# Weighing the first block's values one slot later in a three-stage attention kernel

### What does this kernel compute?

```python
scores = einsum('bhqd,bhkd->bhqk', q, k) / sqrt(16)
scores = where(mask, scores, -1e9)      # stage 2: blocked where the mask is 1
prob = softmax(scores, axis=-1)
out = einsum('bhqk,bhkd->bhqd', prob, v)
out = out.transpose(0, 2, 1, 3).reshape(b, lq, d)
stage 0, 1:  x = x + out @ Wo + bo
stage 1:     x = x + relu(x @ W1 + b1) @ W2 + b2
stage 2:     x = layernorm(out @ Wo + x) * gamma + beta
```

### What does the change do?

The weighing of block 0 moves from slot 8 to slot 9 of the step. In the last unit alone the taking of its sums moves from slot 9 to slot 10; in all other units it stays in slot 11.

```diff
     "act_max_hi": (8, 0), "dve_max_lo": (9, 1), "pe_turn_max": (10, 3), "act_take_max": (10, 3),
-    "pe_weigh": (8, 0), "act_take_sums": (11, 1),
+    "pe_weigh": (9, 0), "act_take_sums": (11, 1),
...
-    ... "act_last_sums": 9, ...
+    ... "act_last_sums": 10, ...
```

More of the change, by code:

```diff
@@ L56 @@
     "act_max_hi": (8, 0), "dve_max_lo": (9, 1), "pe_turn_max": (10, 3), "act_take_max": (10, 3),
-    "pe_weigh": (8, 0), "act_take_sums": (11, 1),
+    "pe_weigh": (9, 0), "act_take_sums": (11, 1),
     "pool_bias": 1, "pool_hand_over": 14, "pool_bias_t": 14, "pe_count": 3, "dve_some": 3,
     "pe_q": (4, 4), "dve_take_q": 4, "act_part_q": 5, "pool_lo_q": 6, "pe_k": (5, 5), "act_take_k": 6, "act_part_k": (7, 6, 6), "pool_lo_k": 8,
-    "pe_fill_v": (4, 5), "act_load_ffn": 14, "act_last_sums": 9, "pe_last_residual": 9, "pe_last_sums": 12, "dve_last_normalise": 12, "pe_last_ctx": 13, "pe_last_weigh": 12,
+    "pe_fill_v": (4, 5), "act_load_ffn": 14, "act_last_sums": 10, "pe_last_residual": 9, "pe_last_sums": 12, "dve_last_normalise": 12, "pe_last_ctx": 13, "pe_last_weigh": 12,
     "act_k_first": (13, 4), "act_turn_joint": (2, 8), "pe_v": ((12, 14), (12, 13), (12, 14)), "act_take_v": 1, "act_x_hi": 14, "pool_x_lo": 14,
```

### Where does the old version spend its time?

One profiled execution on the slowest core, in us unless ns is written; L12 is line 12 of the kernel. 1 busy time (PEld: TensorE's weight loads), 2 busy tenths in 40 slices (PEclk: granted clock), 3 DMA queues, 4 the chain that ended last, 5 costly groups with the idle time before them and its releaser, 6 DMA issues.

```text
span 677.6 us, 16763 instructions
## 1 busy us (share of the span) xinstructions
PE 652.2 (96%) x5376; PEld 554.1 (82%) x5376; DVE 388.3 (57%) x1052; ACT 447.7 (66%) x956; POOL 247.4 (37%) x265
## 2 busy tenths in 40 slices
PE   8799999999999999999999999999999999999884
PEld 7688788888888788888888888888888888878663
DVE  4567666767677653525253526261625877787734
ACT  4367877778787864747465746465656777777642
POOL 4427426444364534141413332222222554553100
PEclk9779999999999999999999999999999999999988
DMA  4746655457686762424242626262534576654110
GB/s 135 197 142 201 189 147 164 134 153 201 174 233 184 199 164 86 127 87 125 80 132 71 167 73 164 73 157 82 143 94 129 143 206 163 196 144 141 58 49 32
DMA packets 94518, 93.82 MB, mean 138 GB/s; under 512 B 17441, under 2 KB 84385, under 8 KB 94449
## 3 DMA queue, kind: packets, MB, share of 16 engines
q1 hardware_dynamic: 90848, 87.21, 45.1%
q10 hardware_dynamic: 2736, 3.34, 1.7%
q0 software_dynamic: 864, 2.40, 1.2%
HBM read 28.69 MB, written 6.29 MB: 52 GB/s over the span
## 4 chain that ended last, share of the span: by engine, by line
PE 79%; issue 6%; DVE 6%; ACT 4%; DMA 3%; SPq 1%; ACTq 1%; POOL 0%; DVEq 0%; POOLq 0%
PE ps_s L548 13%; PE ps_o L613 12%; PE ps_t L594 11%; PE ps_d L668 8%; PE ps_d L679 8%; PE ps_a L494 6%; PE ps_o L494 4%; PE ps_d L642 4%; PE ps_t L589 3%; PE ps_d L649 2%; PE ps_d L632 2%; DVE ps_s L858 1%; DVE mx L852 1%; DVE rcp L870 1%; ACT stack L1102 1%
## 5 line engine op out<-in xcount | busy, mean ns | idle before, releaser
L1138 ACT ACTIVATE probs<-ps_t 128x512 f32<-128x512 f32 x384 | 226.0, 596 | 143.8 <-PE ps_t L594 140.3
L852 DVE TENSOR_REDUCE mx<-ps_s 128x2 f32<-128x512 f32 x288 | 193.2, 688 | 159.0 <-PE ps_s L548 156.8
L548 PE MATMUL ps_s<-stack 96*128 96x256 f32 x576 | 129.6, 308 | 6.4 <-DVE mx L858 2.8
L594 PE MATMUL ps_t<-stack 100*128 100x256 f32 x576 | 117.2, 286 | 0.0
L548 PEld LDWEIGHTS ps_s<-stack 96*128 96x128 f32 x576 | 91.7, 195 | 13.9 <-DVE mx L858 6.9
L858 DVE CUSTOM_DVE_ANT_0 ps_s<-ps_s,bias 128x256 f32<-128x256 f32 x192 | 78.0, 447 | 40.8 <-PE ps_s L548 39.8
L613 PE MATMUL ps_o<-probs,v_c 128*32 128x256 f32 x1520 | 92.0, 382 | 0.5 <-ACT kf L1061 0.5
L594 PEld LDWEIGHTS ps_t<-stack 100*128 100x128 f32 x576 | 89.6, 191 | 2.2 <-ACT probs L1138 1.2
L1308 POOL TENSOR_TENSOR q_parts<-qf,q_parts 128x512 fp32r<-128x512 f32 x23 | 29.2, 1272 | 144.1 <-ACT q_parts L1087 144.1
L613 PEld LDWEIGHTS ps_o<-probs,v_c 128*32 128x32 f32 x1520 | 44.6, 109 | 31.2 <-issue 0.7
L1341 POOL COPY bias_c<-bias_a 128x512 bf16<-128x512 bf16 x24 | 14.6, 609 | 144.9 <-issue 91.1
(11 more groups left out here) (140 smaller groups left out, 1043.9 us busy)
## 6 DMA issues: line engine op xcount, KB each, us to landing
stack<-q_parts SPq DMA_DIRECT2D x144, 128.0 KB, 2.8
stack<-k_parts SPq DMA_DIRECT2D x144, 128.0 KB, 2.5
stack<-stack SPq DMA_DIRECT2D x96, 192.0 KB, 3.3
x_wait<-res SPq DMA_DIRECT2D x16, 256.0 KB, 2.2
xq<-x_wait SPq DMA_DIRECT2D x16, 256.0 KB, 3.2
xkv<-in_ctx SPq DMA_DIRECT2D x16, 256.0 KB, 4.1
res<-x_wait SPq DMA_DIRECT2D x16, 256.0 KB, 2.8
raw<-in_mask SPq DMA_DIRECT2D x16, 256.0 KB, 4.5
```

The costliest lines, as they stand in the source:

```text
L548: last = mm(ps_s[slot % 2][:, q * TOKENS:(q + 1) * TOKENS], q_stack[j][b.p][0:STACK_ROWS, slab, q * P:(q + 1) * P], k_stack[0:STACK_ROWS], ...
L594: last = mm(ps_t[slot % 2][:, k * TOKENS:(k + 1) * TOKENS], k_stack[0:MAX_ROWS, k * P:(k + 1) * P], q_stack[j][c.p][0:MAX_ROWS, slab, :], ...
L852: nc.vector.tensor_reduce(mx[b.p][:, :, place[0], place[1], place[2]], ps_s[slot % 2][:].rearrange("p (t q) -> p t q", t=HALVES), AXIS.X, ...
L1138: nc.scalar.activation(probs[:, probs_at(block_of(slot), slot % BLOCK_SLOTS)], ps_t[slot % 2][:], ACT.Exp, scale=SCALE).then_inc(exp_done, 1)
```

### How long did it take before?

| what | value |
|---|---|
| median of three runs | 676.74 us (675.53 to 678.26) |
| the profiled execution's own time | 679.46 us |
| its span in the trace | 677.6 us |
| PE (TensorE matmul) busy | 652.2 us, 96% |
| ACT (ScalarE) busy | 447.7 us, 66% |
| DVE (VectorE) busy | 388.3 us, 57% |
| POOL (GpSimd) busy | 247.4 us, 37% |
| mean granted TensorE clock | 0.982 of full speed |

### Faster or slower?

Change in run time: +0.4%.

The changed kernel takes 680.23 us (median of 20 runs, 677.09 to 684.7) against 677.6 us for the kernel before (20 runs, 675.53 to 681.14). The ratio is 1.004, with a 95% interval from 1.0024 to 1.0055, so it is slower by about 2.7 us (1.6 to 3.7).

The account below looks back on a forecast made before the run. TensorE was taken as close to gapless, held where VectorE's maxima fall behind, with stage 2 pinned by VectorE. 676.7 - 3.2 (stage 0) + 5.1 (stage 1) = 678.6 us, 8 times in 10 between 675.8 and 681.2.

Parts of the forecast that it names:

- a small gain in stage 0: Slot 11's scores no longer wait for slot 9's biased maximum: about 0.4 us in each of 8 units, minus 3.2 us.
- a larger loss in stage 1: Slot 9's scores wait for slot 7's maximum behind the residual: 0.64 us late in each of eight units, plus 5.1 us.
- one restart of TensorE's pipeline: Stage 0, at slot 11's wait: up to 0.1 us a unit saved, beside 0.35 us for the wait itself.
- The worst case I named: Exponentials' wait takes stage 0's gain; stage 1 pays 0.75 us a unit, stage 2 about 0.1: 683.5 us; slower, chance 0.22.
- Stage 2: VectorE's normalisation, biased maxima and residue run back to back and start when they did before: counted as nothing.

### Why was the prediction right, and what it left out?

I had forecast 678.6 us, 1.9 us over the kernel before, most likely within half a per cent, as a small gain in stage 0 and a larger loss in stage 1. Measured were 680.23 us against 677.6 us, a ratio of 1.004 (1.0024 to 1.0055), so 2.7 us more.

**The main cause of the slower time is stage 1.** There VectorE handles the residual before it takes the row maxima of slot 7. The scores of slot 9 must wait for those maxima, since they overwrite the same bank. In the kernel before, TensorE weighed values meanwhile; after the change it stood still, and slot 9's scores started 0.54 us late in six of the eight steps and 0.64 us late in two (at 312.80 us and not at 312.16 us in one of these). A stage 1 step became 0.66 us longer. With slot 9 used in stage 1 alone the kernel took 684.33 us against 678.93 us, a ratio of 1.0077 (1.0046 to 1.0109). With the residual moved behind the maxima in the changed kernel the extra fell to 0.23 us a step and the time to 677.42 us against 678.93 us; the same move in the kernel before changed nothing (678.48 us against 678.93 us). So most of the loss is the wait for the maxima behind the residual.

I had counted 0.64 us for each of 8 units, read from one unit of the kernel before. That it came so near 0.66 us is partly luck: that unit was one of the two later ones, and I had left out that the matmuls right behind the weighing, now those of the hidden layer, are 0.10 us slower (3.56 us to the turning of the maxima, 3.45 us before). Moving the residual did not remove this 0.10 us; it goes with what stands behind the weighing now.

**Stage 0 gained, as said, and somewhat more.** I had counted 0.4 us a unit, 3.2 us in all; a step became 0.53 us shorter, about 4.3 us over 8. I had allowed for one restart of TensorE's pipeline behind a wait. There were two fewer: slot 11 no longer waits, and slot 9's scores no longer start behind the weighing, where the next matmuls came 0.34 us after them, 0.10 us later than in the even stride. One more wait of this kind, in the step before these eight, is gone too; the steps around it differ by up to 1 us and more between executions, so what that gave can't be read. With slot 9 used in stage 0 alone the kernel took 674.19 us against 678.93 us, a ratio of 0.9947 (0.9926 to 0.9968). The worst case I named, that exponentials would take this gain back, did not happen in stage 0.

**Stage 2 came out at nothing, as said.** VectorE's chain of layer norm and two biased maxima sets the turning of the maxima, 2.74 us after the first statistics in both kernels. The wait that slot 9 gained disappears ahead of that. No run changed stage 2 alone; its undisturbed steps were 22.3 to 22.5 us long with the weighing in either slot. Longer ones, by up to 1.1 us in slot 9 and 2.1 us in slot 8, go with ScalarE waiting for a DMA (L1102), and at the same wait the slots agree: 22.67 us with 1.42 us of waiting in slot 9, 22.73 us with 1.45 us in slot 8. One thing stays open: in the first of these steps the wait was 1.85 to 2.25 us in all three traces with slot 9, giving 23.1 to 23.5 us, and 0.66 to 1.78 us in the five with slot 8, giving 22.4 to 23.0 us. That the change lengthens it is not shown, nor excluded; it would be a cost of about 1 us or less, once.

**The step that was missing is the end of the run.** The sum had no term for the last unit, though the diff moves its weighing and its sums too. From the last bias matmul to the last output matmuls it took 11.45 us before and 13.09 us after. With this unit alone changed the stretch was also 13.09 us. With its sums put back into slot 9, behind a weighing still in slot 9, it was 12.15 us, so 0.94 us were ScalarE's copy of the sums standing behind one more exponential, whose scores TensorE made only after the weighing; the turning of the sums waited for that copy. The remaining 0.7 us went with the later weighing and the exponential it no longer covers.

With that term the sum closes: minus 4.3, plus 5.3, plus 1.6, is plus 2.6 us against 2.7 us measured (1.6 to 3.7). It closes no better than to about 1 us, for the reasons given under stages 0 and 2. And the forecast of 1.9 us came this near with some luck: a gain of stage 0 counted 1.1 us too small nearly made up for the 1.6 us of the end that were not counted at all. The stage terms come from traces, whose steps in stages 0 and 1 repeat within 0.1 us. The end term has been read from traces alone: with only the last unit changed the timed ratio was 1.0014 (0.9991 to 1.0037), which allows it and does not prove it.

The Trainium skill, in "Perfetto Trace Analysis", section "Optimizing Scalar/DVE Operations", says that where these engines aren't saturated but leave bubbles on others, smaller instructions may let work finish sooner. This case agrees with the first half: VectorE was busy for 57% of the span, and TensorE waited for it all the same. What was tried here was another order; smaller instructions were not.

### What carries over to other kernels?

A long operation on the busiest engine is cover for the others, and moving it takes the cover away from whatever stood under it. List what each stage finishes under it now, not only what would stand under it in the new place; here one slot was right in stage 0 and wrong in stage 1, and a slot chosen by stage took 674.19 us where one slot for all took 680.23 us (measured on different chips, where the kernel before took 678.93 and 677.6 us). Check the first and the last pass of a pipeline as terms of their own: an edit that looks like bookkeeping for the last unit cost 0.94 us there.

### What was not expected of the hardware?

Single executions of one kernel spread over 5 to 8 us (677.09 to 684.7 us for the changed one), while their steady steps in stages 0 and 1 repeat within 0.1 us. Part of the spread shows in stage 2, where the step from one turning to the next was 22.4 us when undisturbed and up to 24.5 us in one execution. There it follows one wait, that of ScalarE for a DMA of the stacked parts (L1102): up to 1.26 us of waiting left the step at 22.3 to 22.5 us, and beyond that the step grew about as much as the wait, 23.0 us with 1.78, 23.5 with 2.25 and 24.5 with 3.23 us. So a DMA that is late by less than the slack costs nothing, and one that is later costs the difference. Another part shows in the first 40 us, where the mean granted clock from 20 to 40 us was 0.62 to 0.81 in the eight traces (0.63 in the kernel before, 0.62 in the changed one), so partly at the lower of the two levels. For a change worth a few tenths of a us in each step, the length of a step in one trace tells more than the time of several executions.
